# A cross-attention and quantised-FFN kernel whose context and three weight matrices arrive already transposed, with its call order laid anew

## The edit

The context, Wo, w1 and w2 are handed over transposed. TensorE's 26 transposes of context blocks and four of Wo fall away with the copies that took them out of PSUM; the context is loaded in four chunks of columns, rounded by ScalarE from SBUF into its high part, and VectorE takes the low part from SBUF as well. The two DMA transposes of the FFN weights fall away; the lowered weights are used as they lie. The fold of Wq and Wk starts from Wq as it lands: the shift of Wq's rows (from bq and the row sums), which before was added to Wq ahead of the fold, goes through a small product of its own (`fold_query_shift`) and is added when the fold is taken from PSUM. The shifted Wq is still made, in a tile of its own, for the bias of the keys. The 22 transposes that TensorE runs before its first work become 7 matmuls on a tile of ones. The order of the calls of all five engine programs is laid anew; a part of TensorE's and VectorE's is shown.

```diff
-WARM = 22
-
-
-def build(nc, x, ctx, Wq, bq, Wk, bk, Wv, bv, Wo, bo, w1, b1, w2, b2, out):
+WARM = 7
+
+
...
+    ctx_cols = ctxT.rearrange("(c p) s -> p c s", p=P)
...
-            w2_sb = early_sb("w2_sb", [P, DC, F])
-            w1_sb = early_sb("w1_sb", [P, FB, D])
-            W_rows = {n: early_sb(f"w_{n}", [P, DC, D]) for n in "qkvo"}
+            w2_sb = early_sb("w2_sb", [P, FB, D])
+            w1_sb = early_sb("w1_sb", [P, DC, F])
+            W_rows = {n: early_sb(f"w_{n}", [P, DC, D]) for n in "qkv"}
+            wq_level = early_sb("wq_level", [P, DC, D])
...
-        w1T = sb("w1T", [P, FB, DC, P], BF16)
-        w2T = sb("w2T", [P, DC, FB, P], BF16)
+        w1T = sb("w1T", [P, DC, F], BF16)
+        w2T = sb("w2T", [P, FB, D], BF16)
...
-        with nc.sbuf_tensor("ctx_sb", [P, SB, D], F32) as ctx_sb:
+        with nc.sbuf_tensor("ctx_sb", [P, DC, S], F32) as ctx_sb:
...
-            def turn_context(k):
-
-                pe.wait_ge(ctx_in[sum(hi <= 2 * k for _, hi in CTX_PARTS)], 16)
-                blocks = []
-                for b in range(2 * k, min(2 * k + 2, SB)):
-                    rows = P if b < SB - 1 else S_LAST
-                    blocks += [(ctx_sb[0:rows, b, c * P:(c + 1) * P], c * D + (b - 2 * k) * P) for c in range(DC)]
-                turn_blocks(("ctx", k), EARLY, blocks)
-
             def fold_queries():
 
+                pe.wait_ge(wq_in, 16)
                 pe.wait_ge(wk_in, 16)
-                pe.wait_ge(wq_step, 3 + DC)
                 bank = fill("wkq", EARLY)
                 for j in range(DC):
                     for o in range(DC):
@@ -287,6 +277,17 @@
                                         W_rows["q"][:, o, :], start=(o == 0), stop=(o == DC - 1))
                 full(ins, "wkq")
 
+            def fold_query_shift():
+
+                pe.wait_ge(wk_in, 16)
+                pe.wait_ge(wq_step, 3)
+                bank = fill("shift", EARLY)
+                for j in range(DC):
+                    for o in range(DC):
+                        ins = pe.matmul(bank[:, j:j + 1], W_rows["k"][:, o, j * P:(j + 1) * P], wq_shift[:, o:o + 1],
+                                        start=(o == 0), stop=(o == DC - 1))
+                full(ins, "shift")
...
-                        ins = pe.matmul(bank[:, j:j + 1], W_rows["q"][:, o, j * P:(j + 1) * P], bk_col[:, o:o + 1],
+                        ins = pe.matmul(bank[:, j:j + 1], wq_level[:, o, j * P:(j + 1) * P], bk_col[:, o:o + 1],
...
-                wait_drained(pe, ("ctx", ctx_blocks(c) - 1))
+                pe.wait_ge(ctx_low_ready, c + 1)
...
-            def turn_wo():
+            def fold_values():
 
                 pe.wait_ge(wvo_in, 32)
-                turn_blocks("wo", EARLY, [(W_rows["o"][:, o, c * P:(c + 1) * P], c * D + o * P)
-                                          for c in range(DC) for o in range(DC)])
-
-            def fold_values():
-
-                wait_drained(pe, "wo")
                 bank = fill("wvo", EARLY)
                 for i in range(DC):
...
+                pe.wait_ge(ctx_low_ready, chunk_of(min((2 * k + 2) * P, S) - 1) + 1)
...
-                    pe.wait_ge(weights_turned[0], 16)
+                    pe.wait_ge(weights_lowered, 1)
...
-                    ins = pe.matmul(bank[:, :], y1T[:, c, u * P:(u + 1) * P], w1T[:, h * 4:h * 4 + 4, c, :],
+                    ins = pe.matmul(bank[:, :], y1T[:, c, u * P:(u + 1) * P], w1T[:, c, h * BANK:(h + 1) * BANK],
...
             def warm():
 
-                pe.wait_ge(ident_ready, 2)
+                pe.wait_ge(ones_ready, 1)
                 for _ in range(WARM):
-                    pe.transpose(score[0][:, 0:P], ident[:, :], ident[:, :])
+                    pe.matmul(score[0][:, 0:P], ones[:, :], ones[:, :], start=True, stop=True)
 
             warm()
-            turn_context(0)
+            fold_query_shift()
             fold_queries()
-            turn_context(1)
             fold_key_bias()
-            turn_context(2)
-            turn_context(3)
             project_keys(0, 0)
-            turn_context(4)
             project_keys(0, 1)
-            project_keys(1, 0)
-            turn_context(5)
-            turn_wo()
-            project_keys(1, 1)
-            turn_context(6)
             fold_values()
             fold_value_bias()
+            project_keys(1, 0)
+            project_keys(1, 1)
             turn_queries(0)
             project_keys(2, 0)
...
             turn_queries(0)
             project_keys(2, 0)
+            project_values(0)
             project_keys(2, 1)
+            scores(0, 0)
+            scores(0, 1)
             project_keys(3, 0)
...
-            def turn_ffn_weights(k):
-
-                sp.wait_ge(weights_lowered, k + 1)
-                if k == 0:
-                    sp.dma_start_transpose(w1T[:, :, :, :].rearrange("p b c n -> p (b c) n"),
-                                           y2[:, :, :].rearrange("p a b -> p (a b)")).then_inc(weights_turned[0], 16)
-                else:
-                    sp.dma_start_transpose(w2T[:, :, :, :].rearrange("p c b n -> p (c b) n"),
-                                           o_sb[:, :, :].rearrange("p a b -> p (a b)").bitcast(BF16)).then_inc(weights_turned[1], 16)
-
...
             sp.dma_start(W_rows["q"][:, :, :], Wq.rearrange("(p c) d -> p c d", c=DC)).then_inc(wq_in, 16)
-            for k, (lo, hi) in enumerate(CTX_PARTS):
-                sp.dma_start(ctx_sb[:, lo:hi, :],
-                             ctx_rows[lo * P:hi * P, :].rearrange("(p b) d -> p b d", p=P)).then_inc(ctx_in[k], 16)
-            sp.dma_start(ctx_sb[0:S_LAST, SB - 1, :], ctx_rows[(SB - 1) * P:S, :]).then_inc(ctx_in[len(CTX_PARTS)], 16)
+            load_context(0)
+            load_context(1)
             load_x(0)
-            w_load("v", Wv, wvo_in)
-            w_load("o", Wo, wvo_in)
-            sp.dma_start(w1_sb[:, :, :], w1.rearrange("(b p) d -> p b d", p=P)).then_inc(wff_in, 16)
-            sp.dma_start(w2_sb[:, :, :], w2.rearrange("(c p) f -> p c f", p=P)).then_inc(wff_in, 16)
+            sp.dma_start(W_rows["v"][:, :, :], Wv.rearrange("(p c) d -> p c d", c=DC)).then_inc(wvo_in, 16)
+            sp.dma_start(wo_T[:, :, :], WoT.rearrange("(p c) d -> p c d", c=DC)).then_inc(wvo_in, 16)
+            load_context(2)
+            load_context(3)
+            sp.dma_start(w1_sb[:, :, :], w1T_in.rearrange("(c p) f -> p c f", p=P)).then_inc(wff_in, 16)
+            sp.dma_start(w2_sb[:, :, :], w2T_in.rearrange("(b p) d -> p b d", p=P)).then_inc(wff_in, 16)
+            load_x(1)
+            load_x(2)
             load_residual(0)
-            load_x(1)
+            turn_counts(0)
...
-                act.activation(wkq_high[:, :, :], two_parts("wkq"), ACT.Identity).then_inc(wkq_high_ready, 1)
+                act.wait_ge(wk_shift_ready, 1)
+                for j in range(DC):
+                    act.activation(wkq_high[:, j, :], bank("wkq")[:, j * D:(j + 1) * D], ACT.Identity,
+                                   bias=wk_shift[:, j:j + 1]).then_inc(wkq_high_ready, 1)
 
             def take_key_bias():
                 take("k_bias", k_bias[:, :], bank("k_bias")[:, 0:DC])
 
-            def take_context(k):
-
-                at = 2 * k * P
-                n = min(2 * P, S - at)
-                wait_full(act, ("ctx", k))
-                act.activation(ctx_high[:, :, at:at + n], two_parts(("ctx", k), n), ACT.Identity).then_inc(ctx_high_ready, 1)
+            def round_context(c):
+
+                at, n = CHUNKS[c]
+                act.wait_ge(ctx_in[c], 16)
+                act.activation(ctx_high[:, :, at:at + n], ctx_sb[:, :, at:at + n], ACT.Identity).then_inc(ctx_high_ready, 1)
 
...
-                dst = (y2, o_sb)[k]
-                dst = dst[:, :, :].rearrange("p a b -> p (a b)")
-                act.activation(dst if k == 0 else dst.bitcast(BF16), w[:, :, :].rearrange("p a b -> p (a b)"), ACT.Identity,
+                dst = (w1T, w2T)[k]
+                act.activation(dst[:, :, :].rearrange("p a b -> p (a b)"), w[:, :, :].rearrange("p a b -> p (a b)"), ACT.Identity,
                                bias=unmagic_col[:, 0:1]).then_inc(weights_lowered, 1)
 
...
+
+            def level_queries():
+
                 dve.wait_ge(wq_step, 3)
                 for o in range(DC):
-                    dve.tensor_scalar(W_rows["q"][:, o, :], W_rows["q"][:, o, :], wq_shift[:, o:o + 1], None,
+                    dve.tensor_scalar(wq_level[:, o, :], W_rows["q"][:, o, :], wq_shift[:, o:o + 1], None,
                                       ALU.add).then_inc(wq_step, 1)
+
+            def leave_query_shift():
+
+                src = wait_full(dve, "shift")
+                drain(dve.tensor_scalar(wk_shift[:, :], src[:, 0:DC], 1.0, None, ALU.mult), "shift")
+                wait_drained(dve, "shift")
+                dve.sem_inc(wk_shift_ready, 1)
...
 
             def leave_folded_queries():
 
-                dve.wait_ge(wkq_high_ready, 1)
```

(341 more changed lines are left out.)

668 lines of the change are left out of this document (319 added, 349 removed).

## The computation

```python
def read(query, mem, Wq, bq, Wk, bk, Wv, bv, Wo, bo):     # top_k = 32
    q = query @ Wq.T + bq
    k = mem @ Wk.T + bk
    v = mem @ Wv.T + bv
    scores = einsum('btd,bsd->bts', q, k) / sqrt(256)
    vals, idx = top_k(scores, 32)                         # the rest is set to -inf
    scores = full(-inf).at[..., idx].set(vals)
    attn = softmax(scores)
    return einsum('bts,bsd->btd', attn, v) @ Wo.T + bo

def bitlinear(x, w, b):                                   # act_quant: 8-bit rows, weight_quant: -1, 0, 1
    return einsum('bsd,fd->bsf', act_quant(rmsnorm(x)), weight_quant(w)) + b

def ffn(x, w1, b1, w2, b2):
    return bitlinear(gelu(bitlinear(x, w1, b1)), w2, b2)

# x (1, 2048, 256) f32, ctx (1, 1601, 256) f32, Wq Wk Wv Wo (256, 256), w1 (1024, 256), w2 (256, 1024)
x = x + read(layernorm(x), ctx, Wq, bq, Wk, bk, Wv, bv, Wo, bo)
out = x + ffn(layernorm(x), w1, b1, w2, b2)
```

## The kernel as it stood

| what | value |
|---|---|
| time, median of 3 executions (lowest to highest) | 277.74 us (277.15 to 278.55) |
| span of the profiled execution, from its first to its last instruction | 274.6 us |
| TensorE (PE) busy | 260.8 us, 95% of the span |
| VectorE (DVE) busy | 225.6 us, 82% |
| ScalarE (ACT) busy | 214.0 us, 78% |
| GpSimd (POOL) busy | 147.3 us, 54% |
| chain that ended last, by engine | PE 38%, DVE 30%, POOL 10%, issue 8%, ACT 7%, DMA 3% |

### Its profile

How to read it: one execution, slowest core, us unless ns; L and a number is a source line. 1 busy time by engine, 2 the same in 40 slices (tenths; PEclk the granted TensorE clock), 3 DMA queues, 4 the chain that set the end, 5 groups by cost and what they waited for, 6 DMA issues and landing times.

```text
span 274.6 us, 5389 instructions
## 1 busy us (share of the span) xinstructions
PE 260.8 (95%) x1527; PEld 228.5 (83%) x1527; DVE 225.6 (82%) x978; ACT 214.0 (78%) x323; POOL 147.3 (54%) x229
## 2 busy tenths in 40 slices
PE   7999998999999999999999999998999999997975
PEld 7999998978879897898698878896989887876853
DVE  3653896888949978989888998987798979899695
ACT  2559497673459978999799979995999769959683
POOL 3066768111488428867860588359722894172320
PEclk9999999999999999999999999999999999999999
DMA  6991104410000104122300340033004010321011
GB/s 200 337 362 52 55 2 78 93 25 19 22 21 0 38 4 80 37 60 57 76 23 0 76 97 2 2 81 76 0 2 77 21 41 20 63 72 42 0 38 38
DMA packets 29436, 16.42 MB, mean 60 GB/s; under 512 B 20445, under 2 KB 28190, under 8 KB 29406
## 3 DMA queue, kind: packets, MB, share of 16 engines
q1 hardware_dynamic: 28702, 15.02, 21.0%
q0 software_dynamic: 272, 0.79, 1.0%
q10 hardware_dynamic: 432, 0.26, 0.3%
HBM read 9.77 MB, written 2.10 MB: 43 GB/s over the span
## 4 chain that ended last, share of the span: by engine, by line
PE 38%; DVE 30%; POOL 10%; issue 8%; ACT 7%; DMA 3%; DVEq 2%; SPq 0%; POOLq 0%; ACTq 0%
PE bank L400 13%; PE score L259 11%; DVE cand L1743 8%; PE bank L267 6%; DVE e_all L1778 5%; DVE best L1753 3%; DMA ctx_sb<-in_ctx 3%; PE bank L431 2%; DVE cand L1764 2%; PE bank L455 2%; PE bank L259 2%; POOL row L985 2%; DVEq L1798 2%; ACT g L1336 2%; POOL row L989 1%
## 5 line engine op out<-in xcount | busy, mean ns | idle before, releaser
L400 PE MATMUL bank<-vo,pT 128*128 128x257 f32 (+1 forms) x416 | 96.5, 380 | 0.5 <-ACT pT L1301 0.5
L400 PEld LDWEIGHTS bank<-vo,pT 128*128 128x128 f32 (+1 forms) x416 | 76.4, 190 | 10.9 <-ACT pT L1301 0.9
L1743 DVE MAX8 cand<-s_sb 128x8 f32<-128x50 f32 (+1 forms) x512 | 61.7, 201 | 9.9 <-ACT s_sb L1250 7.3
L259 PE MATMUL score<-k_high,q_low 128*128 128x400 f32 (+1 forms) x128 | 50.1, 391 | 0.4 <-POOL q_low L926 0.2
L259 PE MATMUL score<-k_low,q_high 128*128 128x400 f32 (+1 forms) x128 | 44.3, 346 | 0.0
L259 PE MATMUL score<-k_high,q_high 128*128 128x400 f32 (+1 forms) x128 | 44.0, 344 | 0.0
L1301 ACT ACTIVATE pT<-bank 128x512 f32<-128x512 f32 x64 | 31.4, 514 | 6.5 <-PE bank L267 6.3
L1250 ACT ACTIVATE s_sb<-score 128x400 f32<-128x400 f32 x64 | 30.9, 504 | 6.6 <-PE score L259 3.5
L267 PE MATMUL bank<-ident,e_all 128*128 128x128 f32 (+1 forms) x208 | 30.8, 274 | 3.9 <-ACT pT L1301 1.8
L1031 POOL TENSOR_TENSOR g<-g,b_bc 128x512 f32<-128x512 f32 x24 | 31.2, 1316 | 4.4 <-ACT g L1326 4.3
L1778 DVE SCALAR_TENSOR_TENSOR e_all<-s_sb,best,e_all 128x1601 f32<-128x1601 f32 x16 | 31.6, 1977 | 0.9 <-ACT e_all L1293 0.9
(11 more groups left out here) (162 smaller groups left out, 505.8 us busy)
## 6 DMA issues: line engine op xcount, KB each, us to landing
x_in<-in_x SPq DMA_DIRECT2D x16, 128.0 KB, 2.4
w_sb<-in_L_ffn_w SPq DMA_DIRECT2D x2, 1024.0 KB, 10.7
x_res<-in_x SPq DMA_DIRECT2D x16, 128.0 KB, 2.2
out<-o_sb SPq DMA_DIRECT2D x16, 128.0 KB, 2.0
ctx_sb<-in_ctx SPq DMA_DIRECT2D x2, 512.0 KB, 7.7
ctx_sb<-in_ctx SPq DMA_DIRECT2D x2, 256.0 KB, 4.2
b_bc<-in_L_ffn_b POOLq DMA_DIRECT2D x1, 512.0 KB, 3.6
w_q<-in_L_xattn_Wq SPq DMA_DIRECT2D x1, 256.0 KB, 3.0
```

Source lines behind the costliest of these rows:

```text
L259: ins = pe.matmul(out, a, b, start=(i == 0), stop=(i == len(steps) - 1))
L400: ins = pe.matmul(bank[:, 0:DV], pT[0:n, t % 2, b * P:(b + 1) * P], vo[0:n, b, :], start=(b == 0), stop=(b == SB - 1))
L1743: ins = dve.max(cand[:, t % 2, k:CAND:PIECES], s_sb[:, t % 2, k * PIECE:end])
```

## On the chip

The kernel now needs 3.0% less time.

The kernel takes 270.52 us (median of 4 executions, 266.65 to 271.08) against 277.63 us before (median of 4); the ratio is 0.970 with a 95% interval of 0.963 to 0.977. One of the four new executions counts as slow (271.08 us, over 1.5% above the fastest) and the ratio is worked out without it, so that it is not the quotient of the two medians, 0.974. The kernel is faster, by 7.1 us as the medians go. The span of the profiled execution fell from 274.6 to 268.8 us.

A forecast was written before the change was run, and what follows sets the result against it. The prediction took the start to be bound by loads, fold and first key product, then a TensorE that never rests. It summed 1.4 + 1.7 + 2.9 = 6.0 us, so 277.7 - 6.0 = 271.7 us, between 266.5 and 276.5 us.

The forecast's parts named there:

- the first key product (context times folded matrix) comes 1.4 us earlier: At the start: dropped context transposes and an earlier fold, less shift product, split rounding and larger first context chunk, win 1.4 us.
- the 1.09 us of transposes: Ahead of the first key product on TensorE: eight context transposes, 1.09 us, end just before it and fall away.
- the 0.62 us of waiting: At the start: the fold of Wq and Wk no longer waits for the two passes over Wq, 0.62 us.
- fourteen transposes behind it are worth 1.7 us: Behind the first key product: ten context and four Wo transposes leave a full TensorE, 1.9 us less some overlap, so 1.7 us.
- the first candidates (VectorE's search for the largest scores) win the 2.9 us that they waited for a load of x: VectorE near the start: candidates move ahead of the statistics call that waited for the third load of x, winning 2.9 us.
- in the long middle the new order has little to win, some 5 us at most, and that the tail stays as it is: Middle: TensorE busy 199.5 of 205 us, at most some 5 us to win; tail: same chain of single steps as before.
- The other side: Order fits worse: TensorE's 5.5 us middle idle doubled, tail 4 us longer, 6.0 us lost, 281.2 us; chance of slower 0.08.

## Afterwards

### Why the total came out as predicted and its steps did not

**The main cause.** The kernel became 7.1 us faster because of the new order of calls in the tiles' work. With that order alone, put into the old program, it took 269.5 us against 277.6; with the old order put back into the new program, 280.2 us. The calls of all engines were moved at once, so that what each move gave was not taken apart. In the traces the order took away TensorE's waits for ScalarE, VectorE and GpSimd behind the start: 8.8 us of them before, 3.1 us with the new order alone, of a span that fell by 6.5 us. The Trainium skill, "Perfetto Trace Analysis", section "Optimization Strategies", advises to optimize the engines that block the critical path where the matmul engine is idle waiting for them. This case agrees that such waits are worth removing, with 8.1 us won by the order alone, though it made no engine's work faster.

**The total.** Predicted were 271.7 us, between 266.5 and 276.5 us; measured 270.5 us. The agreement is luck, one of two misses that cancel: 6.0 us were expected from the start and the dropped transposes, and nothing from the order in the middle and the tail. The order gave it all; with the new order in both, the old program took 269.5 us and the new one 270.5, so that the new program as it stands gave nothing, taken as a whole.

**That the first key product (context times folded matrix) comes 1.4 us earlier.** It came 2.4 us later, at 12.73 us instead of 10.36. The step overlooked the shortened warm-up. TensorE was done with it at 4.4 us, stood 1.3 us until Wk landed, and ran the fold of Wq and Wk at the lower of its two rates, in 3.39 us instead of 1.89. With the old warm-up put back the fold took 1.97 us, the first key product started at 11.30 us and the kernel took 268.2 us. Even then there was no gain. Against the 1.09 us of transposes and the 0.62 us of waiting that were to be won, the step left only 0.3 us for all that the new fold adds; the shift product ahead of the fold alone costs 1.2 us, from 6.27 to 7.45 us, and the high and low parts of the folded matrix, rounded in two halves, take 0.84 and 0.87 us where they took 0.60 and 0.69. In place of the dropped transposes TensorE stood 1.10 us ahead of the product, which started at 11.30 us, just behind the end of that rounding at 11.20 us. With the old program and only the new order of tiles this product started at 11.10 us, so that the start with the old warm-up is about even, as far as single traces can tell: the old program's start, the same in two traces, brought it at 10.36 and at 11.10 us.

**That fourteen transposes behind it are worth 1.7 us.** About right, as far as two traces tell. From the first key product to the start of the last score matmul the old program with the new order took 11.10 to 231.65 us, the new one with the old warm-up 11.30 to 229.74 us: 220.6 and 218.4 us, 2.1 us less (the calls of the start are ordered differently in the two as well).

**That the first candidates (VectorE's search for the largest scores) win the 2.9 us that they waited for a load of x.** The mechanism was wrong. The wait lay on the chain of before, but that chain was followed back through VectorE at a place where TensorE had work of its own: it was busy 18.96 of the 18.96 us from 10.30 to 29.26 us. The run with the new order of tiles alone kept that wait at 2.86 us and still took 269.5 us, with TensorE busy 25.55 of the 25.70 us from 24.3 to 50 us; in the old kernel these were 24.62 us, so that only 1.1 us of idle time lay there. In the new kernel the first candidates start at 30.2 us, later than before, since the scores they need come later.

**That in the long middle the new order has little to win, some 5 us at most, and that the tail stays as it is.** This is the step that failed: it was left out of the sum, at nothing. From 50 to 255 us TensorE was busy 199.5 of 205 us, and of the 5.5 us of idle time 4.3 us were won: it is now busy 203.8 of the same 205 us. Among them are the 1.46 us, up to 250.0 us, in which TensorE waited for two copies of turned weights; they went when ScalarE was made to do these copies ahead of a table load and a gelu, behind which they had stood, and TensorE was given 0.59 us of FFN work in between. Behind 255 us, where the tail was counted from, the idle time went only from 5.5 to 4.7 us. What could have warned is the chain: a TensorE that is busy 95% of the span but is only 38% of the chain may be held up by others, and an order of calls can take such waits away. It is a hint and no measure: the share was 70% with the new order alone, at 269.5 us, and 83% in the new kernel, at 270.5 us.

**The other side.** An order that fits the chip worse, at 281.2 us, was given as the strongest way to lose. It did not come about; but the new program with the old order took 280.2 us, 9.6 us more than with its own and 2.6 us more than the old program with that same order.

**What adds up.** From 277.6 us the order of the tiles takes 8.1 us (269.5); the dropped transposes, the new loads and fold with the old warm-up take another 1.3 us (268.2), and the short warm-up gives 2.4 us back (270.5); the intervals resolve neither of these two. In the traces of the two kernels the first key product comes 2.4 us later, from there to the last score matmul it takes 220.2 us instead of 225.4, and from there to the end 35.9 us instead of 38.8: 5.8 us in all, by which the span fell.

### What to carry to other kernels

When a change brings a new program together with a new order of calls, price the two apart, and test them apart by splicing one kernel's order into the other's program. Small waits of the main engine scattered over a long steady stretch are not a floor, as 4.3 of 5.5 us went here: list them with the engine that ends each, and see whether that engine had the needed call standing behind something that nobody waited for. When the first work of TensorE is moved or its warm-up cut, look at how long its first matmuls take in the trace.

### What the runs showed of the hardware that was not expected

TensorE's rate at the start went with what it did ahead of it. Behind the old warm-up of 22 transposes the fold of Wq and Wk took 1.89, 1.89 and 1.97 us in three traces, behind the short one of 7 matmuls 3.39 us in both of its traces; in the new kernel and in the same with the old warm-up it started at the same 7.45 us. Busy time by stretch in the new kernel (stretch, length, busy us and instructions of PE, PEld, DVE, ACT and POOL, then PEclk, the granted clock as a share of full speed, DMA share, GB/s):

```profile
4.40:7.40 3.00, 1.68 (x9) 1.68 (x9) 0.95 (x4) 0.87 (x1) 0.00 (x0) 1.00 1.04 268
7.40:10.80 3.40, 3.40 (x11) 2.81 (x12) 1.15 (x2) 0.00 (x0) 1.89 (x2) 1.00 0.94 307
10.80:13.70 2.90, 1.80 (x14) 1.74 (x13) 1.95 (x4) 1.66 (x4) 0.00 (x0) 1.00 1.06 394
13.70:17.80 4.10, 4.10 (x14) 3.80 (x14) 2.79 (x7) 1.95 (x3) 2.88 (x5) 0.58 1.02 347
```

The fold from 7.45 to 10.84 us ran at the lower of the two levels (1.2 of 2.4 GHz; 3.39 us for what took 1.89), although the granted clock reads 1.00 there: here the column does not show that level, and the time of the matmuls does. Later TensorE stood 1.1 us ahead of its first key product, ran five products at a pitch of about 0.18 us, and then got half the clock from about 13.75 to 17.2 us, at a pitch of 0.33 us. In the new program with the old order it stood 2.74 us up to 46.39 us, and from about 47.1 to 50.5 us it was again granted 0.50. In the profiled execution with the warm-up of 22 transposes in the new kernel neither the slow fold nor a stretch at 0.50 was seen up to 48 us; but two of that kernel's four executions had a mean granted clock of 0.987 and 0.994, so that the old warm-up does not rule out stretches at the lower level. The Trainium skill, "TensorE: Matmul & The Clock Gate", section "What's actually happening", has it that "the default state is throttled, and activity releases the throttle"; the slow fold behind the short warm-up agrees.

What the slow fold and the half clock cost stays open. Another execution of the new kernel had a mean granted clock of 1.000, against 0.994 in the profiled one, and nearly the same span (268.6 and 268.8 us), so the half clock alone does not make the 2.4 us between the short and the old warm-up. In the new program with the old order the two executions with the lowest mean clock (0.982) took 278.6 us and the four with 0.994 took 280.2 to 280.7 us: there a lower mean clock did not go with a longer time. And one of the new kernel's four executions took 266.65 us, with no trace that says why.
